# A GAT layer's bias: added by ScalarE in exp and relu, instead of by products on TensorE

**Profiler page.** One profiled execution on the slowest core, in us unless ns is written; L12 is line 12 of the kernel. 1 busy time (PEld: TensorE's weight loads), 2 busy tenths in 40 slices (PEclk: granted clock), 3 DMA queues, 4 the chain that ended last, 5 costly groups with the idle time before them and its releaser, 6 DMA issues.

```text
span 651.0 us, 9376 instructions
## 1 busy us (share of the span) xinstructions
PE 623.1 (96%) x3551; PEld 527.9 (81%) x3551; DVE 535.8 (82%) x511; ACT 413.9 (64%) x338; POOL 7.6 (1%) x17
## 2 busy tenths in 40 slices
PE   6888999999899999999999999999999999999897
PEld 4677888888767888888888888888888887996564
DVE  5996799997888888888888888888888885676774
ACT  5655677776657677677767777767776771361463
POOL 1000000000000000000000000000000000000000
PEclk9999999999999999999999999999999999999999
DMA  8992988897865999999999999999999995574000
GB/s 348 415 427 104 387 348 347 356 369 304 345 255 206 377 372 363 344 378 360 365 348 372 372 370 338 369 382 350 359 364 376 359 376 202 191 251 186 0 2 26
DMA packets 22495, 201.21 MB, mean 309 GB/s; under 512 B 2757, under 2 KB 3141, under 8 KB 7882
## 3 DMA queue, kind: packets, MB, share of 16 engines
q1 hardware_dynamic: 22474, 200.93, 79.6%
HBM read 200.52 MB, written 0.39 MB: 309 GB/s over the span
## 4 chain that ended last, share of the span: by engine, by line
PE 74%; DVE 13%; ACT 7%; issue 3%; DMA 2%; POOL 0%; SPq 0%; ACTq 0%
PE ps L1223 19%; PE ps L1225 19%; PE ps L1224 19%; ACT whi L453 5%; DVE wlo L756 4%; DVE wlo L814 3%; PE ps L1537 3%; DMA raw<-stream_d 2%; PE ps L1331 2%; PE ps L1472 2%; PE ps L1644 1%; PE ps L1652 1%; PE ps L1661 1%; PE ps L1403 1%; PE ps L1278 1%
## 5 line engine op out<-in xcount | busy, mean ns | idle before, releaser
L756 DVE TENSOR_TENSOR wlo<-raw,whi 128x3072 fp32r<-128x3072 f32 (+2 forms) x107 | 347.7, 3251 | 52.1 <-ACT whi L453 51.4
L453 ACT ACTIVATE whi<-raw 128x3072 fp32r<-128x3072 f32 (+2 forms) x107 | 287.5, 2688 | 58.5 <-PE ps L1225 58.5
L1223 PE MATMUL ps<-whi,xTh 128*128 128x512 f32 (+2 forms) x470 | 184.3, 392 | 5.6 <-DVE wlo L756 1.7
L1224 PE MATMUL ps<-wlo,xTh 128*128 128x512 f32 (+2 forms) x470 | 178.8, 380 | 0.0
L1225 PE MATMUL ps<-whi,xTl 128*128 128x512 f32 (+2 forms) x470 | 178.6, 380 | 0.0
L1223 PEld LDWEIGHTS ps<-whi,xTh 128*128 128x128 f32 x470 | 88.7, 189 | 24.0 <-DVE wlo L814 3.8
L1225 PEld LDWEIGHTS ps<-whi,xTl 128*128 128x128 f32 x470 | 88.7, 189 | 18.2
L1223 PE MATMUL ps<-whi,oTh 128*128 128x384 f32 x292 | 99.6, 341 | 2.9 <-DVE oTl L930 2.0
L1224 PEld LDWEIGHTS ps<-wlo,xTh 128*128 128x128 f32 x470 | 88.6, 188 | 16.1
L1224 PE MATMUL ps<-wlo,oTh 128*128 128x384 f32 x292 | 98.1, 336 | 0.0
L1225 PE MATMUL ps<-whi,oTl 128*128 128x384 f32 x292 | 98.1, 336 | 0.0
(11 more groups left out here) (278 smaller groups left out, 516.6 us busy)
## 6 DMA issues: line engine op xcount, KB each, us to landing
raw<-stream_d SPq DMA_DIRECT2D x111, 1536.0 KB, 8.4
raw<-stream_d SPq DMA_DIRECT2D x18, 768.0 KB, 12.2
hTs<-rows_d SPq DMA_DIRECT2D x4, 384.0 KB, 11.1
gqm<-rows_d SPq DMA_DIRECT2D x4, 384.0 KB, 11.6
raw<-stream_d SPq DMA_DIRECT2D x1, 1472.5 KB, 6.1
raw<-stream_d SPq DMA_DIRECT2D x1, 1280.0 KB, 7.2
pa<-rows_d SPq DMA_DIRECT2D x3, 384.0 KB, 12.4
gz<-rows_d SPq DMA_DIRECT2D x3, 384.0 KB, 12.7
```

The source lines that it names most:

```text
L453: nc.scalar.activation(whi[:, k % S, 0:n], raw[:, k % R, 0:n], ACT.Copy).then_inc(hi_ready, 1)
L756: V.tensor_tensor(wlo[:, k % S, 0:n], raw[:, k % R, 0:n], whi[:, k % S, 0:n].bitcast(F32), ALU.subtract).then_inc(lo_ready, 1)
L1223: mm(out, sh, wh, start=first, stop=False, skip_group_check=shared)
L1224: mm(out, sh, wl, start=False, stop=False, skip_group_check=shared)
```

**Timings so far.**

| what | value |
|---|---|
| median of 3 runs | 652.84 us |
| the profiled execution's own time / its span | 652.79 us / 651.0 us |
| PE busy | 623.1 us, 96% of the span |
| DVE busy | 535.8 us, 82% |
| ACT busy | 413.9 us, 64% |
| stretch 100.50 to 116.00 us: PE / DVE / ACT busy | 15.35 / 14.38 / 11.25 of 15.50 us |
| the same stretch: granted TensorE clock / DMA | 1.00 / 357 GB/s |

**Reference program.**

```python
def gat_conv(x, src, dst, W, a_src, a_dst, b, heads, out_ch):
    n = x.shape[0]
    h = (x @ W).reshape(n, heads, out_ch)                 # 8 heads of 768 channels
    alpha_src = jnp.einsum('nhc,hc->nh', h, a_src)
    alpha_dst = jnp.einsum('nhc,hc->nh', h, a_dst)
    e = jax.nn.leaky_relu(alpha_src[src] + alpha_dst[dst], NEG_SLOPE)
    m = jax.ops.segment_max(e, dst, num_segments=n)
    ...
    alpha = p / denom[dst]
    msg = h[src] * alpha[:, :, None]
    out = jax.ops.segment_sum(msg, dst, num_segments=n)
    return out.reshape(n, heads * out_ch) + b             # b is b1, 8 * 768 numbers

h = gat_conv(x, src, dst, W1, a_src1, a_dst1, b1, H1, D)
h = jax.nn.elu(h)
out = gat_conv(h, src, dst, W2, a_src2, a_dst2, b2, 1, D)
```

**Patch.** The six bias products of each head go, with the two tiles that fed them. The bias lies in `small` as 48 columns of 128 channels; ScalarE adds it as the bias operand of exp and relu, in twelve operations of 128 columns in place of two of 768. The aggregation signals each of its two banks, and ScalarE takes the first while the second is still being made.

```diff
-("b1", P)
+("b1", 48)
...
-        b1s = sb("b1s", [112, P], F32R)
-        pick = sb("pick", [112, 48], F32R)
...
             def elu_exp(n):
 
-                act.wait_ge(agg_out, n)
-                y = ps[:, 2:4, 0:HALF]
                 wait(act, oTl_ready, n - 1)
-                nc.scalar.activation(eb[:].rearrange("p (a n) -> p a n", a=2), y, ACT.Exp)
-                nc.scalar.activation(yb[:].rearrange("p (a n) -> p a n", a=2), y, ACT.Relu).then_inc(y_ready, 1)
+                for bank in range(2):
+                    act.wait_ge(agg_out if bank else agg_first, n)
+                    for f, to in ((ACT.Exp, eb), (ACT.Relu, yb)):
+                        for b in range(3 * bank, 3 * bank + 3):
+                            at = PC["b1"][0] - 6 + b
+                            bias = small[:, at + 6 * n:at + 6 * n + 1] if isinstance(n, int) else small[:, bass.ds(n * 6 + at, 1)]
+                            ins = nc.scalar.activation(to[:, b * P:(b + 1) * P], ps[:, 2 + bank, (b % 3) * P:(b % 3 + 1) * P], f,
+                                                       bias=bias)
+                ins.then_inc(y_ready, 1)
...
-            V.tensor_tensor(pick[:], ident[0:112, 0:48], ident[0:112, 64:112], ALU.add)
-            link(V.tensor_copy(b1s[:], sm("b1")[0:112, :]))
-            V.tensor_tensor(b1s[64:112, :], sm("b1")[64:112, :], b1s[64:112, :].bitcast(F32), ALU.subtract).then_inc(b1_ready, 1)
...
                 for b in range(KD):
                     out = ps[:, 2 + b // 3, (b % 3) * P:(b % 3 + 1) * P]
-                    mm(out, hsb[:, d, b * P:(b + 1) * P], ATs, start=True, stop=False)
-                    r = pick[:, 6 * h + b:6 * h + b + 1] if isinstance(h, int) else pick[:, bass.ds(h * 6 + b, 1)]
-                    ins = mm(out, b1s[:], r.broadcast_to([112, P]), start=False, stop=True)
-                ins.then_inc(agg_out, 1)
+                    ins = mm(out, hsb[:, d, b * P:(b + 1) * P], ATs, start=True, stop=True)
+                    if b in (2, 5):
+                        ins.then_inc(agg_out if b == 5 else agg_first, 1)
...
-            pe.wait_ge(b1_ready, 1)
             aggregate(0, 0)
```

More of the change, by code:

```diff
@@ L47 @@
 _at = 0
-for _n, _w in (("a1T", 96), ("b1", P), ("wr", 48), ("ebias", 8), ("gb1", 2), ("gb2", 2), ("bm1", 2), ("fg1b", 2)):
+for _n, _w in (("a1T", 96), ("b1", 48), ("wr", 48), ("ebias", 8), ("gb1", 2), ("gb2", 2), ("bm1", 2), ("fg1b", 2)):
     PC[_n] = (_at, _at + _w)
@@ L234, in build @@
         y_ready = sem("y_ready")
-        b1_ready = sem("b1_ready")
+        agg_first = sem("agg_first")
         elu_ready = sem("elu_ready")
@@ L1772 @@
     a1 = np.stack([a["L0_gnn_a_src1"], a["L0_gnn_a_dst1"]], -1)
-    b1 = np.zeros((P, P), np.float32)
-    b1[0:48] = b1[64:112] = a["L0_gnn_b1"].reshape(48, P)
+    b1 = part(a["L0_gnn_b1"], 48)
     small = np.concatenate([
```

**Effect.** Run time stayed within half a per cent, down by 0.28%.

The changed kernel takes 650.35 us (median of 22 runs, 649.31 to 652.28), against 652.62 us for the kernel before in the same session (22 runs, 650.97 to 653.49). The ratio is 0.9972, with a 95% interval of 0.9965 to 0.9979: 1.4 to 2.3 us faster. The profiled execution took 650.18 us, its span is 648.4 us.

What follows compares the result with a forecast made beforehand. TensorE, hardly resting, was taken to bound the first GAT's steps, with a ScalarE and VectorE loop close behind. Six steps (2.4 us) and the first aggregation (up to 0.5 us) gave about 2.5 us: 650.4 us, range 648.0 to 653.0.

Steps and rivals of the forecast that it cites:

- over 0.3%: Whole kernel: the outcome of being faster by more than 0.3%, given a chance of 0.53.
- 2.4 us from six steps: First GAT, steps h = 2 to 7: some 0.4 us won in each, 2.4 us together.
- up to 0.5 us from the first aggregation: First GAT: the first aggregation lies on the chain by itself and gives up to 0.5 us.
- ScalarE waited 0.42 us in each step for TensorE: First GAT steps: ScalarE's wait before copying the new head out of PSUM, 2.1 us in five steps.
- 0.4 us of each step is won: First GAT steps: of 0.54 us saved only some 0.4 us is won; beyond that ScalarE and VectorE set the step.
- TensorE's saving: First GAT aggregation: six bias products fewer a head, 12 of 18 passes stay, about 0.54 us of TensorE saved a head.
- ScalarE's longer work: First GAT, exp and relu: twelve operations take at most 3.4 us in place of 1.52 us; about 1.8 us of growth hidden.
- The kernel was to end slower: Sign: over 0.35 us per operation, VectorE waits about a microsecond each step, time about 656 us; slower had chance 0.10.
- The step of the last head: First GAT, head 7: counted among the six steps of about 15.5 us, with some 0.4 us won like the others.

**Why the time came out near the prediction, and its sum did not.**

A step here is the work on one head, heads 2 to 7, from one transpose of the attention matrix to the next.

**The main cause.** The change gains about 1.5 us that the traces can place, and hardly any of it where the prediction looked for it. VectorE no longer prepares two bias tiles ahead of the first attention scores, which gives 0.69 us; 0.33 us come around the first aggregation, 0.44 us between the transpose of the last step and the LayerNorm, and 0.08 us in the five steps before it. With VectorE's preparation put back alone, the stretch from its mask to the first scores took 8.11 us, where it took 8.12 us before the change and 7.43 us after it. With the 48 products put back alone, 0.70 us were lost, 0.22 us of it around the first aggregation and 0.48 us behind the transpose of the last step. The measured interval, 1.4 to 2.3 us, holds 1.5 us; the medians differ by 2.27 us, and where the other 0.7 us come from stays open.

**The time.** 650.4 us was predicted, with a range of 648.0 to 653.0 us, and 650.35 us was measured. The direction and the size were right, though the gain of 0.28% lies just short of the over 0.3% that was held most likely. The sum that led to them was not right. It had 2.4 us from six steps and up to 0.5 us from the first aggregation; about 0.5 and 0.33 us came. The preparation, which the prediction didn't count, made up 0.69 us, and the open 0.7 us the rest, so that the time agrees so closely is luck.

**The step that failed.** The prediction said that ScalarE waited 0.42 us in each step for TensorE ahead of the copy of a head, that the loop through ScalarE and VectorE would set the step once this wait was gone, and that so 0.4 us of each step is won. The five steps gained 0.08 us together. The prediction took a wait on one engine for the room of the whole loop. Before the change ScalarE waited, copied and rounded while VectorE was subtracting a chunk and making the scores, and VectorE was done only 0.1 us before ScalarE came to the softmax's exp, at 103.37 and 103.48 us in one step:

```profile
103.08 0.29 DVE L912 TENSOR_REDUCE stat<-gz 128x1 f32<-128x128 f32 x1
```

```profile
103.48 0.39 ACT L490 ACTIVATE gz<-gz,stat 128x128 f32<-128x128 f32 x1
```

The path by VectorE was therefore as long as the one through TensorE. After the change that wait is gone, and ScalarE waits 0.4 us for VectorE's scores instead; the step stays at 15.49 us. Two runs show both loops: VectorE's sum for the ELU, cut to half its channels, makes the step 15.09 us in the changed kernel and leaves it at 15.46 us in the kernel before, where the loop through TensorE still holds it.

**TensorE's saving.** It was put at 0.54 us a head from the twelve passes of another product; the aggregation went from 1.96 to 1.26 us, so 0.70 us: the twelve passes left follow each other faster than the twelve that it was estimated from. In the steps the saving turned into a wait: TensorE stood still for 0.76 us ahead of the transpose, where it hardly stood before.

**ScalarE's longer work.** At most 3.4 us for the twelve operations and 1.8 us of room beside VectorE was forecast, "just enough". They take 3.19 us where the two took 1.52, and the sum of the ELU starts when VectorE is free, 0.2 us after ScalarE's last result. With two wide operations and no bias in their place the five steps took 77.35 us, against 77.37 with the twelve; so this was right, and narrowly. The kernel was to end slower if each of the twelve took over 0.35 us; they follow each other at 0.25 us. In the step of the last head VectorE has less to do and waits 1.3 us for them, and the gain from that step's transpose to the LayerNorm stays at 0.44 us; with the wide operations it is 0.22 us more.

**The step of the last head.** It was counted as one of six alike. It is the only one of them that gained, 0.44 us behind its transpose: there VectorE has one subtraction of a chunk less, and before the change ScalarE waited 2.0 us for TensorE ahead of rounding the ELU:

```profile
158.07 0.84 ACT L517 ACTIVATE oTh<-yb 128x768 fp32r<-128x768 f32 x1 [1.98 <-PE ps L1403]
```

After the change that rounding waits 1.0 us for VectorE's sum instead, and starts 6.39 us behind the transpose, where it started 6.86 us behind it.

**What to carry to other kernels.**

A wait that goes away shortens a loop only by the room that every other path around it has: before taking it as won, look at when the other engines finish in that wait. Two equal loops are told apart by cutting a little work out of each in turn and reading the distance between two like instructions, not the total. And count the preparation that a removed operation needed: here three short operations ahead of a chain of dependences were worth 0.69 us, and the 30 products between the transposes of the six steps 0.08 us.

**What the runs showed of the hardware.**

**TensorE's granted clock fell for some microseconds in the middle of work**, in some executions and not in others: at about 45 to 52 us in four of the seven traces, and in two of these once more. Two stretches of the kernel after with VectorE's sum cut to half (start and end, length, then busy time and instructions of TensorE, its weight loads, VectorE, ScalarE and GpSimd, then granted clock, DMA share and GB/s):

```profile
48.00:50.00 2.00, 2.00 (x6) 1.55 (x5) 0.84 (x5) 1.52 (x3) 0.00 (x0) 0.50 1.02 422
...
66.00:68.00 2.00, 2.00 (x7) 1.54 (x6) 1.17 (x4) 1.76 (x1) 0.00 (x0) 0.50 1.11 430
```

0.50 is the 1.2 GHz level. TensorE had waited before the first fall, with 0.92 us of work in the two microseconds from 44 us. In the trace of the kernel after it had waited as much, with 0.98 us of work from 42 to 44 us, and the clock stayed at 1.00; so what decides is open. The first fall cost nothing, since VectorE's chain sets that stretch, from its mask to the first scores: it took 7.44 us here and 7.43 us in the trace without a fall. With the second fall the next stretch, up to the transpose of the step of head 2, took 19.50 instead of 18.11 us, 1.4 us more. In the other trace with a second fall, at 56 to 60 us, that of the kernel with VectorE's preparation put back, it took 19.43 us.

**Narrow ScalarE operations with a bias column follow each other at 0.25 us** for 128 columns: in the kernel after four groups of three start at 105.83, 106.58, 107.33 and 108.07 us, the bias address from a loop register included, and one of them lasts 0.35 to 0.47 us. The Trainium skill, "ScalarE: Activation LUTs", section "What ACT_TABLE_LOAD costs", gives about 0.28 us and 0.83 ns per element for one operation with such a bias and an overlap of 0.09 us between two; by that, an estimate, 0.29 us from start to start. The trace shows less, and the trace decides.
